# Reordering the start of a deformable-convolution sampling loop, and the last result store on a second queue

## The diff under test

1. TensorE turns the first half's offsets after two taps of the second convolution instead of five; the other seven taps follow.
2. VectorE makes the fourth tile's table (`windowed(3, 1)`) ahead of the maximum of the offsets, and leaves it out of the loop behind the flag.
3. TensorE multiplies the second tile's samples ahead of the flag's transpose, and transposes the fourth table between it and the reading of the flag. The loop behind the flag leaves both out. The samples' code becomes a function of its own with the same instructions.
4. Of the last group of results (tiles 30 and 31) SyncE's queue stores only the first half. ScalarE's queue stores the second, behind a wait for the last residual addition, after both branches.

```diff
             def results():
                 for first, last in zip(RESULTS, RESULTS[1:]):
                     sp.wait_ge(S["fin"], last)
-                    for h in range(2):
+
+                    for h in range(2 if last < NT else 1):
                         sp.dma_start(out_t[h][:, first:last], SQ[h * 64:h * 64 + 64, first:last, :]).then_inc(S["out_done"], 16)
...
                     for b in range(2):
                         samples_T(r * 2 + (2 + b), b)
+            act.wait_ge(S["fin"], NT)
+            act.dma_start(out_t[1][:, RESULTS[-2]:NT], SQ[64:P, RESULTS[-2]:NT, :]).then_inc(S["out_done"], 16)
 
         @block.vector
...
             def body(t, u):
                 if live(t, 0):
-                    if t > 2:
+                    if t > 3:
                         windowed(t, u % 2)
...
             weigh_lines(1)
             windowed(2, 0)
+            windowed(3, 1)
             dve.wait_ge(S["off_ok"], 2)
...
+            def samples(j, b, w):
+                pe.wait_ge(S["wsT_ok"], j * 3 + 3)
+                pe.wait_ge(s_win[w], windows_in(j, w))
+                past(pe, S["smp_ok"], j)
+                for s_ in range(SUB):
+                    for g, k0 in ((0, 0), (1, KS - LO)):
+                        i = nc.tensor.matmul(
...
+                i.then_inc(S["smp_ps"], 1)
+
             def body(t, u):
-                if live(t, 0) and t > 2:
+                if live(t, 0) and t > 3:
                     tables_T(t, u % 2)
-                if live(t, 1):
...
+                if live(t, 1) and t > 2:
+                    samples(t - 1, (u - 1) % 2, (u - 1) % NW)
                 if live(t, 2):
...
-            convolve(1, (4, 0, 1, 2, 3))
+            convolve(1, (4, 0))
             offsets(0)
-            convolve(1, (5, 6, 7, 8)).then_inc(S["off_ps"], 1)
+            convolve(1, (1, 2, 3, 5, 6, 7, 8)).then_inc(S["off_ps"], 1)
             tables_T(0, 0)
             offsets(1)
             tables_T(1, 1)
             pe.wait_ge(S["const_in"], 16)
             pe.wait_ge(S["off_ok"], 2)
-            body(1, 1)
+            samples(0, 0, 0)
             tables_T(2, 0)
+            samples(1, 1, 1)
             pe.wait_ge(S["far_ok"], 3)
             nc.tensor.transpose(bank[7][0:1, 256:256 + P], far[:], ident[:]).then_inc(S["farT_ok"], 1)
+            tables_T(3, 1)
```

More of the change, by code:

```diff
@@ L1254, in tables_T @@
                         i.then_inc(S["wsT_ps"], 1)
+            def samples(j, b, w):
[5 more added lines that the diff above has]
+                        i = nc.tensor.matmul(
+                            bank[3 + s_ // 4][C * g:C * g + C, 0:LO * 64].rearrange("c (k r n) -> c k r n", k=LO, r=2)[:, :, :, s_ % 4 * SH:s_ % 4 * SH + SH],
+                            win[:, w, s_ * C:s_ * C + C],
+                            wsT[:, b, k0:k0 + LO].rearrange("s k (r n) -> s k r n", r=2)[:, :, :, s_ * SH:s_ * SH + SH], start=True, stop=True)
+                i.then_inc(S["smp_ps"], 1)
             def body(t, u):
-                if live(t, 0) and t > 2:
+                if live(t, 0) and t > 3:
                     tables_T(t, u % 2)
-                if live(t, 1):
[L1260 to L1270, removed]
+                if live(t, 1) and t > 2:
+                    samples(t - 1, (u - 1) % 2, (u - 1) % NW)
                 if live(t, 2):
```

## What the kernel has to compute

```python
x = x + _L0_conv_ref(_gn(x), ...)              # attention block
x = x + _L1_conv_ref(_gn(x), kernel, bias, offset_kernel, offset_bias)

# inside _L1_conv_ref, viewed as 64 x 64 pixels, KS = 9 taps, 64 channels
off = conv3x3(x, offset_kernel) + offset_bias  # 27 numbers for each pixel
oyox = off[..., :18].reshape(..., 9, 2)        # where each tap samples
mask = sigmoid(off[..., 18:])                  # its weight
gyx = base + 1 + patch + oyox
samples = xp[b, ys, xs]                        # four neighbours of each tap
bil = einsum('bhwkg,bhwkgc->bhwkc', w, samples) * mask[..., None]
out = einsum('bhwc,cf->bhwf', bil.reshape(..., 9 * 64), kernel) + bias
```

## The kernel as it stood

| | |
|---|---|
| time, median of 3 runs | 264.52 us (263.84 to 266.64) |
| the profiled execution's own time | 264.27 us |
| its span in the trace | 262.5 us |
| TensorE matmul busy | 239.9 us (91%) |
| TensorE weight load busy | 206.6 us (79%) |
| VectorE busy | 180.6 us (69%) |
| ScalarE busy | 172.1 us (66%) |
| GpSimd busy | 68.5 us (26%) |
| share of TensorE in the chain that ended last | 74% |
| granted TensorE clock | full in all 40 slices |

### One profiled run, no edit

The page is one execution under the profiler, slowest core; times in us unless marked ns, Lnnn a source line. Parts: engine busy times, 40 slices in busy tenths (PEclk is TensorE's granted clock), DMA queues, the critical chain, the costliest instruction groups (busy, mean ns, idle before and its releaser), DMA issues.

```text
span 262.5 us, 13380 instructions
## 1 busy us (share of the span) xinstructions
PE 239.9 (91%) x5566; PEld 206.6 (79%) x5566; DVE 180.6 (69%) x643; ACT 172.1 (66%) x411; POOL 68.5 (26%) x230
## 2 busy tenths in 40 slices
PE   6798989999999999999989987599999999999993
PEld 6486768877787788888877756599999999999983
DVE  0477988888888887877876368757767575857420
ACT  1546778777877877788766427266677676766761
POOL 2004948600598318942236200000000000000000
PEclk9999999999999999999999999999999999999999
DMA  7730000001000010001000222222232222322352
GB/s 127 105 54 17 4 5 5 2 5 36 10 5 4 10 33 10 4 2 31 19 4 14 43 72 90 88 84 85 86 101 85 87 85 86 105 85 86 103 123 43
DMA packets 23911, 13.42 MB, mean 51 GB/s; under 512 B 19562, under 2 KB 19818, under 8 KB 23850
## 3 DMA queue, kind: packets, MB, share of 16 engines
q1 hardware_dynamic: 20682, 11.89, 17.3%
q10 hardware_dynamic: 3168, 0.66, 1.6%
HBM read 10.19 MB, written 2.34 MB: 48 GB/s over the span
## 4 chain that ended last, share of the span: by engine, by line
PE 74%; DVE 12%; ACT 4%; issue 4%; DMA 3%; DVEq 0%; SPq 0%; ACTq 0%
PE psum L1266 14%; PE psum L1252 13%; PE psum L1159 9%; PE psum L1277 7%; PE psum L1130 6%; PE psum L1086 5%; PE psum L1080 4%; PE psum L1140 4%; PE psum L1070 4%; ACT vv L585 3%; DMA X<-in_x 3%; PE psum L1237 2%; DVE mx L805 2%; PE psum L1038 2%; DVE ws L901 2%
## 5 line engine op out<-in xcount | busy, mean ns | idle before, releaser
L632 ACT ACTIVATE wsT<-psum 128x384 f32<-128x384 f32 x96 | 40.2, 492 | 13.6 <-PE psum L1252 13.6
L1266 PE MATMUL psum<-wsT,win 128*64 128x80 f32 x1024 | 42.5, 236 | 2.1 <-issue 1.8
L1266 PEld LDWEIGHTS psum<-wsT,win 128*64 128x64 f32 x1024 | 37.4, 137 | 7.6 <-ACT wsT L632 4.9
L1252 PE MATMUL psum<-ident,ws 128*128 128x128 f32 x288 | 38.5, 279 | 4.0 <-DVE ws L904 3.6
L642 ACT ACTIVATE smp<-psum 128x320 f32<-128x320 f32 x64 | 24.5, 435 | 22.3 <-PE psum L1266 22.3
L901 DVE TENSOR_TENSOR ws<-tg 128x144 f32<-128x144 f32 (+2 forms) x192 | 37.4, 264 | 0.3 <-PE psum L1252 0.2
L1252 PEld LDWEIGHTS psum<-ident,ws 128*128 128x128 f32 x288 | 30.9, 141 | 6.9 <-DVE ws L904 5.0
L1159 PE MATMUL psum<-xT,wqkg 64*128 64x128 f32 x384 | 30.0, 287 | 3.9 <-ACT vv L585 3.6
L922 DVE TENSOR_TENSOR SQ<-psum,Y 128x64 f32<-128x64 f32 x32 | 7.1, 223 | 34.7 <-PE psum L1277 34.7
L1159 PEld LDWEIGHTS psum<-xT,wqkg 64*128 64x128 f32 x384 | 24.7, 187 | 6.6 <-issue 5.7
L594 ACT ACTIVATE pr<-pr 128x512 f32<-128x512 f32 x32 | 20.2, 630 | 12.6 <-DVE pr L808 12.6
(11 more groups left out here) (157 smaller groups left out, 392.6 us busy)
## 6 DMA issues: line engine op xcount, KB each, us to landing
win<-padded SPq DMA_DIRECT2D x32, 128.0 KB
win<-padded SPq DMA_DIRECT2D x32, 124.0 KB
out<-SQ SPq DMA_DIRECT2D x6, 128.0 KB, 4.1
padded<-X SPq DMA_DIRECT2D x42, 16.0 KB
X<-in_x SPq DMA_DIRECT2D x2, 256.0 KB, 5.8
X<-in_x ACTq DMA_DIRECT2D x2, 256.0 KB, 5.9
padded<-X SPq DMA_DIRECT2D x16, 14.0 KB
out<-SQ SPq DMA_DIRECT2D x2, 96.0 KB, 2.3
```

What stands on the lines that cost most here:

```text
L632: nc.scalar.activation(wsT[:, b, 3 * a:3 * a + 3].rearrange("s k t -> s (k t)"), bank[a][:, 0:3 * P], ACT.Copy).then_inc(S["wsT_ok"], 1)
L1252: i = nc.tensor.transpose(bank[k // 3][:, k % 3 * P:k % 3 * P + P], ws[:, b, k], ident[:])
L1266: i = nc.tensor.matmul(bank[3 + s_ // 4][C * g:C * g + C, 0:LO * 64].rearrange("c (k r n) -> c k r n", k=LO, r=2)[:, :, :, s_ % 4 * SH:s_ ...
```

## Timing with the edit

Faster: a run takes 1.2% less time than it did.

The changed kernel takes 260.86 us (median of 4 runs, 260.57 to 262.35) against 265.22 us of the kernel before in the same comparison (263.84 to 266.64). The ratio is 0.9877, with a 95% interval of 0.9839 to 0.9914: 1.2% faster, which is 3.3 us of 265.2 (2.3 to 4.3 us).

The account below looks back on a forecast made before the run. The prediction took VectorE's work up to the fifth table to set the loop's start, and TensorE's unchanged 2.97 us per tile to bound the loop. Sum: 264.5 - 2.5 (start) - 0.6 (last store) = 261.4 us, range 260.0 to 263.6.

Parts of the forecast that it names:

- The fourth table ahead of the flag: Before the flag: VectorE makes this table there for 1.29 us; flag about 0.4 us later, fifth table's turning 2.5 us earlier.
- with both done beforehand: Behind the flag: TensorE, left with two output products and one tile's samples, about 2.7 us, waits for VectorE instead.
- its way to a loss: At the flag's transpose: second samples wait on a late window, flag and loop start over 2 us later, 265.5 us.
- The earlier turning back: Offset convolution: turning begins about 1.1 us earlier, VectorE's second-half eviction at most 1.0 us earlier; term taken as 0.9 us.
- The last store: At the kernel's end: on two queues the second half lands up to 0.8 us earlier; term taken as 0.6 us.
- The feared delay of ScalarE: At the kernel's end: ScalarE's way out of its branch may eat some of the up to 0.8 us saved.

## Afterwards

### Why the prediction was right

The forecast was 261.4 us, a gain of 3.1 us; measured were 260.86 us and a ratio of 0.9877 (0.9839 to 0.9914), which is 3.3 us of 265.2 (2.3 to 4.3). The main cause of the gain is that TensorE's loop starts 2.73 us earlier, counted from the end of the first offset convolution: its fifth table is turned 18.06 us after that point instead of 20.79. The rest is a tail shorter by 0.5 us. Two terms of the sum had an account that the traces correct: what the second tile's samples are worth, and what bounds the earlier turning.

- **The fourth table ahead of the flag.** The prediction said that this makes the flag later but takes the fourth table out of the time behind it, and that VectorE's hats and fifth table would set the start instead of TensorE's leftover work. The forecast was 5.3 us from the flag to the turning of the fifth table; the trace shows 5.35 (8.18 before), with TensorE idle for 1.49 us ahead of it. In the kernel before VectorE already set the start, one table earlier: TensorE waited 1.89 us for the fourth table, turned it 5.20 us behind the flag, and came to the fifth one period of 2.98 us later. Now the fifth stands in that place, and the gain of the move is that period less what the table costs on the way to the flag. With only the table and the samples moved, the flag came 1.31 us later, the fifth table was turned 1.53 us earlier (the prediction's sum leaves 1.6 us for this, 2.5 less 0.9), and the kernel took 263.07 us, ratio 0.9936 (0.9908 to 0.9965). With the table behind the flag again and all else changed the kernel took 266.37 us, slower than before: the fifth table was turned at 22.48 us instead of 18.06, of which 1.6 us are a fallen clock (below) and 2.8 us the order. The move is a little under half of the 3.3 us.
- **Where the prediction's account was wrong: the second samples.** It said that TensorE turned the fifth table late because it still had the second tile's samples and the fourth table to do, and gains "with both done beforehand". Only the table is needed; in the kernel before, too, the samples lay ahead of the 1.89 us in which TensorE waited. With the samples put back behind the flag the fifth table was turned at 17.89 us instead of 18.06, since they fit into the 1.49 us in which TensorE waits. Ahead of the flag they stand before its transpose: the maximum of the offsets was complete at 162.08 us (the last reduction starts at 161.93 and takes 0.15) and was transposed at 162.47. The prediction had named this as its way to a loss, by over 2 us if a window of the image came late. The samples waited last for the eviction of their own table and not for a window, and the price was 0.33 us on the flag (12.71 us after the end of the first offset convolution against 12.38) and 0.17 us on the fifth table. Where no table is made beside them they cost more: with the table behind the flag the flag stayed at 12.71 us, against 11.34 with the earlier turning alone.
- **The earlier turning back: the term was too small.** The prediction took 0.9 us, because VectorE's eviction of the second half could not start before the second convolution ends, and took that end as fixed. This bound was wrong in two ways. The convolution itself ended 0.2 us earlier (4.61 us after the first half's eviction instead of 4.81; why is not shown), and VectorE's eviction moved by 1.19 us. And the chain did not run through that eviction: TensorE turned the second half's offsets only behind the first table, before at 158.04 us, 0.7 us after the eviction was done (156.85 and 0.48). The first half's offsets and the first table were each turned 1.30 us earlier, and the second half's offsets with them. With this edit alone the fifth table was turned 1.28 us earlier; the ratio of 0.9986 (0.9941 to 1.0032) does not show it by itself, but in runs at a mean granted clock of 0.997 or more the kernel took 262.9 us against 264.3 us.
- **The last store.** The forecast was 0.6 us. Over eight traces the time from the start of the last residual addition to the end of the span is 3.93 to 4.21 us with one queue and 3.42 to 3.76 us with two, 0.5 us between the means (4.09 and 3.57). The feared delay of ScalarE did not come: it issued 0.25 us after that addition began. In times the store is within the spread: alone it gave a ratio of 0.9985 (0.9954 to 1.0016).
- **The sum holds because the terms do not overlap.** 1.5 us (table), 1.3 us (turning back) and 0.5 us (store) are 3.3 us. Each part was measured alone, and the first two, 1.53 and 1.28 us, add up to 2.81 us against the 2.73 us of both together. That the ratio of the whole change also gives 3.3 us is in part luck, as its interval spans 2 us and the medians are 4.4 us apart. So is the nearness of the forecast: its term for the turning was 0.4 us too small, that for the store 0.1 us too large.
- **What the prediction left out: the clock.** In the kernel with the table behind the flag and the samples ahead of it, TensorE idled 2.96 us before the fourth table, the granted clock stood at 1.00 up to the end of this wait and at 0.54 over the 3.2 us behind it, and the same nine transposes took 1.94 instead of 1.20 us. The Trainium skill says of the array's clock in "TensorE: Matmul & The Clock Gate", section "What's actually happening", that "the default state is throttled, and activity releases the throttle"; this trace agrees, with a granted clock of 1.00 in the busy loop (174 to 180 us) and one near 0.5, that is 1.2 instead of 2.4 GHz, behind the wait. The falls near 146 us in two traces, told in the last section, came with TensorE shown as mostly busy and do not follow from it. The runs also speak for the new start: of the runs of kernels that make the fourth table ahead of the flag (changed kernel, the move alone, without the samples, with the store back) 4 of 24 had a mean granted clock under 0.995. Of the runs of those that have the start of the kernel before behind the flag (it, the turning back alone, the second queue alone) it was 35 of 62, and with the wait of 2.96 us 10 of 10. That the fewer falls come from the shorter waits behind the flag is likely but not shown run by run: only profiled executions tell where the clock fell, and one of the places seen is ahead of the change.

### What to carry to other kernels

Behind a branch or a barrier, find which engine's work the others wait for last before the steady loop begins, and put that engine's next piece ahead of the barrier even if the barrier itself gets later: here one table of 1.3 us, paid by VectorE on the way to the flag, brought the loop forward by 1.5 us net of what it cost. A piece of another engine that would fit into its own wait gains nothing by the same move, and may stand in the way of the barrier. Compare traces from a fixed event just ahead of the change, and compare runs of like granted clock, or a gain of half a per cent is lost in the spread.

### What the hardware showed

- The clock can also fall at the start of the offset convolution, ahead of everything that was changed. In the trace of the kernel with only the table and the samples moved (columns: us, busy us and count of PE, PEld, DVE, ACT, POOL, then granted clock, DMA share, GB/s):

```profile
144.00:146.00 2.00, 1.96 (x16) 1.80 (x16) 1.67 (x8) 0.49 (x3) 0.64 (x4) 1.00 0.23 42
146.00:148.00 2.00, 1.68 (x35) 0.98 (x42) 0.96 (x5) 1.93 (x6) 1.40 (x2) 0.72 0.27 49
148.00:150.00 2.00, 2.00 (x48) 1.03 (x40) 0.00 (x0) 0.53 (x2) 0.00 (x0) 0.50 0.19 33
```

  TensorE is shown as nearly fully busy before this fall, with 16 instructions in 2 us, small ones of the group norm's statistics. The kernel before has the same in these 2 us (1.96 us busy, 16 instructions) and kept a clock of 1.00, so they alone do not settle it and the cause stays open. The first convolution's eviction then came 4.31 us after ScalarE's work before it, and not 2.75 as in the trace with the turning back alone: 1.6 us, the size of most of the difference between that profiled execution (265.29 us) and its kernel's median (263.07). The same instructions in the same order kept full clock in six of eight traces, among them the kernel's before, and lost it in that one and in that of the samples without the table.
- A fall does not cost what the slower matmuls take, if it falls where TensorE would have waited anyway: with the store alone on two queues TensorE ran at half clock for 3 us behind the flag, and the fifth table was turned at the same 20.79 us after the first eviction as in the trace with full clock (kernel before).
